# Regrouping the portions of the second-layer output product (out1) on TensorE over the slots of a two-tile round

**Profiler page.** One profiled execution on the slowest core, in us unless ns is written; L12 is line 12 of the kernel. 1 busy time (PEld: TensorE's weight loads), 2 busy tenths in 40 slices (PEclk: granted clock), 3 DMA queues, 4 the chain that ended last, 5 costly groups with the idle time before them and its releaser, 6 DMA issues.

```text
span 887.1 us, 16988 instructions
## 1 busy us (share of the span) xinstructions
PE 772.7 (87%) x6032; PEld 608.0 (69%) x6032; DVE 635.5 (72%) x701; ACT 586.4 (66%) x901; POOL 485.8 (55%) x502
## 2 busy tenths in 40 slices
PE   0247777899999999999999999999999999999997
PEld 0225555677777777777777777777777777778777
DVE  2767677688776877778777778778777778777720
ACT  1445667576767768676777768676767768676842
POOL 6877776574737567475737566475737576000000
PEclk9999898999999999999999999999999999999999
DMA  8501111110101111110101111110101111000000
GB/s 174 169 8 21 16 23 13 22 16 12 24 12 24 12 21 14 18 17 11 22 12 24 12 22 12 22 14 11 22 12 24 13 22 12 9 9 9 8 9 2
DMA packets 63713, 20.59 MB, mean 23 GB/s; under 512 B 51917, under 2 KB 62507, under 8 KB 63474
## 3 DMA queue, kind: packets, MB, share of 16 engines
q1 hardware_dynamic: 47746, 16.07, 8.0%
q0 software_dynamic: 15936, 4.11, 5.8%
HBM read 14.87 MB, written 0.01 MB: 17 GB/s over the span
## 4 chain that ended last, share of the span: by engine, by line
PE 52%; DVE 21%; ACT 12%; issue 10%; POOL 3%; DMA 1%; SPq 0%; ACTq 0%; DVEq 0%; POOLq 0%
PE acc L753 9%; DVE ring L603 8%; PE ring L709 7%; PE px L724 6%; PE mid L737 6%; PE px L725 6%; PE px L728 6%; DVE lo L614 6%; ACT hi L366 5%; DVE onehot L542 5%; POOL emb L352 3%; PE acc L868 3%; ACT parts L366 2%; PE mid L823 2%; PE mid L682 2%
## 5 line engine op out<-in xcount | busy, mean ns | idle before, releaser
L352 POOL DMA_INDIRECT emb<-in_tbl,idx x498 | 485.6, 975 | 265.1 <-issue 196.5
L603 DVE TENSOR_TENSOR ring<-ring,opA 128x1024 f32<-128x1024 f32 x192 | 229.8, 1226 | 100.1 <-PE ring L709 93.7
L366 ACT ACTIVATE hi<-ring 128x1024 fp32r<-128x1024 f32 x192 | 196.7, 1025 | 136.2 <-DVE ring L603 103.4
L614 DVE TENSOR_TENSOR lo<-ring,hi 128x1024 fp32r<-128x1024 f32 x192 | 229.3, 1221 | 24.9 <-ACT hi L366 21.5
L724 PE MATMUL px<-hi,w0h 128*128 128x512 f32 x384 | 176.0, 458 | 0.0
L709 PE MATMUL ring<-embT,c 117*128 117x512 bf16 x320 | 116.4, 398 | 47.0 <-DVE lo L614 38.7
L753 PE MATMUL acc<-gram,w1T 128*128 128x128 f32 x1170 | 155.2, 284 | 0.0
L725 PE MATMUL px<-hi,w0l 128*128 128x512 f32 x384 | 153.9, 401 | 0.0
L753 PEld LDWEIGHTS acc<-gram,w1T 128*128 128x128 f32 x1170 | 138.7, 193 | 8.1 <-issue 8.1
L366 ACT ACTIVATE gram<-mid 128x640 f32<-128x640 f32 x128 | 90.4, 706 | 63.7 <-PE mid L737 62.6
L728 PE MATMUL px<-lo,w0h 128*128 128x512 f32 x384 | 121.0, 397 | 0.0
(11 more groups left out here) (100 smaller groups left out, 808.1 us busy)
## 6 DMA issues: line engine op xcount, KB each, us to landing
diag<-erow SPq DMA_DIRECT2D x512, 10.0 KB
emb<-in_tbl,idx POOLq DMA_INDIRECT x498
idb<-in_idsT SPq DMA_DIRECT2D x14, 218.8 KB
w1T<-in_W1T SPq DMA_DIRECT2D x1, 2496.0 KB, 12.0
idb<-in_idsT SPq DMA_DIRECT2D x2, 437.5 KB
gram<-in_tabs SPq DMA_DIRECT2D x1, 875.0 KB
gram<-in_denseT SPq DMA_DIRECT2D x1, 640.0 KB, 21.6
gram<-in_W_top SPq DMA_DIRECT2D x1, 512.0 KB, 12.5
```

What stands on the lines that cost most here:

```text
L352: pool.indirect_dma_start(out=emb[:, n, f - LOOK, :], out_offset=None, in_=tables[f], in_offset=bass.IndirectOffsetOnAxis(ap=idx[:, n, f:f ...
L366: return act.activation(dst, src, ACT.Copy)
L603: dve.tensor_tensor(ring[e % 2][:, :, :], ring[e % 2][:, 1:2, :].broadcast_to([P, 2, COLS]), opA[:, k % 2, :, :], ALU.mult).then_inc(produ ...
L614: op = dve.tensor_tensor(lo[:, e - 1, :, :], ring[e % 2][:, :, :], hi[:, e - 1, :, :].bitcast(F32), ALU.subtract)
```

**Old kernel.**

- Median of three runs: 890.54 us
- Profiled execution, its own time: 888.96 us
- Its span in the trace: 887.1 us
- TensorE matmul (PE) busy: 772.7 us, 87%
- VectorE (DVE) busy: 635.5 us, 72%
- ScalarE (ACT) busy: 586.4 us, 66%
- out1 matmuls, L753: 155.2 us busy, 1170 recorded
- TensorE idle before the picks L709, until a low part L614: 38.7 us over 27 waits
- Matmul busy in the stretch 400 to 500 us: 94.61 of 100 us

**Task.**

```python
B, F, D, H = 2048, 39, 16, 128
e = stack([tbl_f[ids[:, f]] for f in range(39)], axis=1)      # (B, 39, 16)
x, outs = e, []
for W in (W0, W1):                                           # (128, 39*39), (128, 128*39)
    inter = (x[:, :, None, :] * e[:, None, :, :]).reshape(B, x.shape[1] * F, D)
    x = einsum('bid,hi->bhd', inter, W)
    outs.append(x.sum(axis=-1))                              # out0, out1: (B, 128) each
h = concatenate(outs + [dense_ctx], axis=1)                  # (B, 272)
h = maximum(h @ W_top1 + b_top1, 0)                          # 512
h = maximum(h @ W_top2 + b_top2, 0)                          # 256
y = h @ W_top3                                               # (B, 1)
```

**Modification.** The portions of out1 are cut anew. Nothing else moves, and all 39 fields of both tiles are still multiplied once. The even slots 16, 18 and 20 get no portion; slots 22, 24 and 26 keep 6, 5 and 5 fields in place of 8, 8 and 7. The odd slots 15, 17, 19, 21, 23 and 25 get 9, 10, 10, 10, 11 and 12 fields in place of 6, 6, 6, 3, 8 and 8.

```diff
-OUT1 = [(15 + i, 0, 6 * i, min(F, 6 * i + 6)) for i in range(7)] + \
-       [(22 + i, 1, 8 * i, min(F, 8 * i + 8)) for i in range(5)]
-
-TAIL_OUT1 = [(16, 0, 6, 11), (17, 0, 11, 20), (18, 0, 20, 25), (19, 0, 25, 31), (20, 0, 31, 35), (21, 0, 35, F)] + OUT1[7:]
+OUT1 = [(15, 0, 0, 9), (17, 0, 9, 19), (19, 0, 19, 29), (21, 0, 29, F),
+        (22, 1, 0, 6), (23, 1, 6, 17), (24, 1, 17, 22), (25, 1, 22, 34), (26, 1, 34, F)]
+
+TAIL_OUT1 = [(16, 0, 9, 14), (17, 0, 14, 21), (18, 0, 21, 25), (19, 0, 25, 31), (20, 0, 31, 35), (21, 0, 35, F)] + OUT1[4:]
```

**Outcome.** Slower: a run takes 0.73% more time than it did.

The kernel with the change took 896.43 us, median of five runs (895.18 to 897.22), against 890.15 us before (888.33 to 891.4, five runs). The ratio is 1.0073, with a 95% interval of 1.0055 to 1.0092: the change made the kernel 0.7% slower. The profiled execution took 896.43 us, and its span is 894.5 us against 887.1.

What follows compares the result with a forecast made beforehand. Blocks were taken as bound by VectorE or a nearly full TensorE; the terms summed to +1.08 us a round, +7.6 us over seven rounds, cut to +6.5 for hidden time: 897 us, between 890 and 901, slower at 0.68.

Steps and rivals of the forecast that it cites:

- That blocks of two slots are bound either by VectorE or by TensorE, and only the latter answer to out1's place: Steady rounds: picks at 468.92 and 492.61 us waited 1.90 and 1.13 us for VectorE; those at 456.28 and 505.08 did not.
- Three fields more in slot 15, +0.68 us a round: Slot 15 gains three fields where nothing was idle, at 0.225 us a field: +0.68 us a round.
- Two fields fewer in slots 18 and 19, paid back as a wait for the gram copy, about 0: Slots 18 and 19: two fewer fields return as a wait for the gram copy, so about 0.
- Slot 21, from 3 to 10 fields, +0.27: Slot 21's longer portion would end near 492.9 us against the next pick at 492.61: +0.27 us a round.
- Slots 22 and 23, +0.58: Slot 22's two removed fields free 0.45 us, some 0.1 kept; slot 23's three more cost 0.68: together +0.58 us.
- Two fields fewer in slot 26, -0.45: Slot 26 loses two fields on a full TensorE: -0.45 us a round.
- The sum: All slots' terms together: +1.08 us a round, times seven rounds +7.6 us; the last, short round about neutral.
- The prediction's deduction to 6.5 us: Whole kernel: some of the +7.6 us was expected to hide in waits, so +6.5 us was taken.
- The way to the other side, an earlier start of VectorE's chain worth 1 us a round: Slots 18 to 23: odd-slot picks up to 0.9 us earlier end waits like the 1.13 us one; 883 us, faster 0.17.

**Why the prediction was right.**

The main cause of the 0.7%: the change emptied or thinned slots 18, 20 and 22, each the first of the two slots of a block, and TensorE then stood idle inside the blocks. Between 250 and 840 us its waits for ScalarE's copy of the first gram half went from 3.7 to 11.2 us (3.6 us of this behind slot 16, where VectorE bounds the block and nothing is lost) and those for VectorE's `sq`, which the third pick of a block needs, from 1.7 to 8.6 us, while the waits at the block starts fell only from 21.8 to 12.7 us. With portions put back into these three slots alone, and all else of the change kept, the kernel took 889.85 us against 889.58 before (ratio 1.0006, interval 0.9993 to 1.0018). With the thin first slots alone, and every block's number of fields as before, it took 896.99 us (1.0084, interval 1.0055 to 1.0114), 7.4 us more than before; its blocks explain 5.4 us of this (0.77 us in each of seven rounds), and the rest is not accounted for.

- **That blocks of two slots are bound either by VectorE or by TensorE, and only the latter answer to out1's place: right.** The blocks of slots 16, 17 and of 24, 25 kept their 12.64 and 12.45 us to 0.01 us, though one lost two fields and the other gained one. The block of slots 20 and 21, VectorE's before by a wait of 1.13 us, lengthened only as far as its longer portion outlasted that wait.
- **Three fields more in slot 15, +0.68 us a round: right.** Measured 12.51 against 11.86 us, +0.65. The price, 0.225 us a field, was the difference between sixteen and twelve matmuls (1.87 and 1.42 us), spread over two fields.
- **Two fields fewer in slots 18 and 19, paid back as a wait for the gram copy, about 0: right.** 12.47 before, 12.46 after; the wait is 0.47 us, two fields are 0.45. With the wait covered the block took 12.03 us.
- **Slot 21, from 3 to 10 fields, +0.27: right** (11.24 to 11.50, +0.26). The term let slot 21's portion start when it did before, though six fields had left slot 20, and gave no reason why they should free nothing. The reason is a wait that the prediction did not name: TensorE's third pick stood 1.16 us for VectorE's `sq`. That the term came out is in part luck.
- **Slots 22 and 23, +0.58: a little too much.** Measured 12.47 to 12.95, +0.48. Only 0.1 us of slot 22's two fields was thought to be kept; with the three fields more in slot 23 at 0.68, the measured sum means that 0.2 us was kept.
- **Two fields fewer in slot 26, -0.45: right where nothing disturbed it** (12.89 to 12.44). In two of the four rounds ScalarE's copy of looked-up embeddings began late, and the gain was lost; why it began late is not shown.
- **The sum.** 0.65 - 0.01 - 0.01 + 0.26 + 0.48 - 0.45 = +0.92 us a round, where 1.08 was forecast; times seven rounds 6.4 us, and 6.3 us was measured (890.15 to 896.43). That the two agree so closely is in part luck: the -0.45 leaves out the disturbed rounds of the traced run (1.16 and 0.53 us), and with the median of four rounds, in which slots 26 and 27 gave back only 0.18 us, the sum would be 1.19. The prediction's deduction to 6.5 us, for time that hides in waits, was not worked out; it came close because the term of slots 22 and 23 was too large.
- **The way to the other side, an earlier start of VectorE's chain worth 1 us a round: it did not come.** The picks of the odd slots came earlier only until they met a wait. In slot 20 VectorE was itself the one waited for, and in slots 18 and 22 TensorE, not VectorE, set the block's end.
- **What the sum hid.** It put the largest plus on slot 15, as if the fields moved there were the loss. But the blocks bound by TensorE gained and lost four fields each (+3, +1; -2, -2): across blocks the move is neutral (the fields that slots 16, 17, 20, 21, 24 and 25 lost or gained fall into waits for VectorE). With the change's number of fields in every block, but portions kept in slots 18, 20, 22 and 24, the kernel took 889.0 us against 889.57 (0.9995, interval 0.9979 to 1.0011). The loss is what slots 18, 20 and 22 failed to give back: 0.43, 0.25 and 0.26 us a round, by which the blocks of the change (12.46, 11.50, 12.95 us) stand above those of the kernel with these slots filled again (12.03, 11.25, 12.69).

**What to carry to other kernels.**

Filler work on a full engine is worth most where the engine would otherwise stand and wait for another, and a wait at a block's end that belongs to another engine's chain is not the only such place: a shared buffer's evacuation inside the block is one too, and it shows in no profile as long as the filler covers it. Before moving filler, ask of each place that it leaves what the next instruction waits for, and price that wait: here two fields (0.55 us) were enough for slot 18 and none was a loss. A count per place (which blocks are bound by whom, what their totals gain and lose) tells more than a sum of all moves.

One way to take the wait itself away would be a second `mid`, the PSUM tile that both gram halves share; it was not tried. The Trainium skill's "PSUM — Partial Sum Buffer" (section on the matmul accumulator) gives PSUM 8 banks of 2 KiB per partition, and this kernel's `ring`, `px`, `acc` and `mid` take 4, 1, 1 and 2 of them, all eight; no run here shows the limit.

**What was not expected of the hardware.**

In a kernel with the change's fields per block, but five of them in each of slots 16 and 17 in place of all ten in slot 17, one idle stretch of 2.34 us on an otherwise full TensorE was followed, in some rounds and not in others, by a granted clock of 0.52 and a block of 13.10 us in place of 12.01. Seven of ten runs of that kernel show a mean clock of 0.975 to 0.983 and took 892.36 to 899.12 us; with the same idle time split into 0.62 and 1.63 us, all ten runs stood at 0.987 or above and the median was 889.0 us. The Trainium skill's "TensorE: Matmul & The Clock Gate" (Part 1, the clock gate) has TensorE's clock at one of two levels, 1.2 or 2.4 GHz, by how busy it has been of late; the trace agrees, with 0.52 right after the idle stretch and 1.00 before it. Only the one run of that kernel was traced, so that its slower runs lost their time in the same place is inferred from their clocks and from the kernel with the split idle time. The kernel before shows the same in one of five rounds with 1.90 us of idle time: a granted clock of 0.66 over the next 5 us and a block of 13.54 us in place of 12.47. Why the same idle time is followed by a fall in one round and not in the next is not shown. These runs suggest that idle time that is free by the chain of waits may still cost, if it comes in one piece.
